# Seven tiles of the first graph layer's product among the edge-counting products, in-degrees summed by chunks, and two edits of the routed loop, in a two-layer graph and expert network

## The diff under test

Seven of the ten tiles of the first layer's product with W go into the edge-counting stage: about one product of the 28 follows each window, into PSUM banks 4 to 7, and ACT copies each finished tile unscaled into h; DVE scales these seven tiles in the graph stage. The sum of the out-degrees of the last two windows goes from ACT to DVE. The in-degrees are summed in three chunks, and their spreading by PE goes behind the second and third of the twelve products. In the routed loop turn_hidden goes into the middle of raise_up, and the loads of the expert's number and ring slot go behind the first step of bring_down and are kept in registers. The second layer's routed sums are made in the output itself, with the rows of empty places left out by a bound, and the copy at the end goes.

```diff
+EARLY_TILES = 7
@@ stage_adjacency
-    FIFTH = NW // 5
+    SUMMED = [5, 10, 15, 20, 23]
...
-            dve.wait_ge(part_summed, 5 * NT)
+            dve.wait_ge(counts_placed, NW)
+            dve.tensor_reduce(parts[:, :, 5:6], st.counts[:, :, SUMMED[-1] * WIN:], AX_X, ALU.add).then_inc(part_summed, 1)
+            dve.wait_ge(part_summed, 5 * NT + 1)
             dve.tensor_reduce(st.out_deg, parts, AX_X, ALU.add)
         @block.tensor
         def _(pe):
+            steps = [(t, k) for t in range(EARLY_TILES) for k in range(KT)]
+
+            def early_products(w):
+
+                for t, k in steps[w * len(steps) // NW:(w + 1) * len(steps) // NW]:
+                    if t == 0 and k == 0:
+                        pe.wait_ge(st.graph_w_loaded, 16)
+                        pe.wait_ge(x_ready, KT)
+                    if k == 0 and t >= 4:
+                        pe.wait_ge(st.early_placed, t - 3)
+                    last = pe.matmul(st.bank[BANKS + t % 4][0:TS, :], st.turned[:, k, t * TS:(t + 1) * TS],
+                                     st.graph_w[:, k, :], start=(k == 0), stop=(k == KT - 1))
+                    if k == KT - 1:
+                        last.then_inc(made, 1)
...
                     pe.matmul(bank, zeros[:, 0:TS], zeros, start=False, stop=True,
                               skip_group_check=True).then_inc(window_summed, 1)
+                    early_products(w)
...
+                while placed < EARLY_TILES and w * KT * EARLY_TILES // NW >= KT * (placed + 1):
+                    act.wait_ge(made, placed + 1)
+                    act.copy(st.early_h[placed], st.bank[BANKS + placed % 4][0:TS, :]).then_inc(st.early_placed, 1)
+                    placed += 1
@@ stage_graph
+    SPREAD_AFTER = {1: (0, 1), 2: (2,)}
...
+            dve.wait_ge(norm_ready, 1)
+            for s in range(EARLY_TILES):
+                dve.tensor_scalar(h[s], h[s], src_norm[:, s:s + 1], None, ALU.mult).then_inc(early_scaled, 1)
...
-                    dve.tensor_reduce(by_target, st.counts.rearrange("p s n -> p n s"), AX_X,
-                                      ALU.add).then_inc(targets_summed, 1)
+                    for c, (c0, cn) in enumerate(CHUNKS):
+                        dve.tensor_reduce(by_target[:, c0:c0 + cn], st.counts[:, :, c0:c0 + cn].rearrange("p s n -> p n s"),
+                                          AX_X, ALU.add).then_inc(targets_summed, 1)
...
-                for s in range(NT):
+                for s in range(0 if i else EARLY_TILES, NT):
...
-                    if i == 0 and s == NT - 3:
-                        pe.wait_ge(targets_summed, 1)
-                        for c, (c0, cn) in enumerate(CHUNKS):
-                            pe.matmul(st.bank[4 + c][:, 0:cn], st.ones[0:TS, :], by_target[:, c0:c0 + cn],
-                                      start=True, stop=True).then_inc(row_spread, 1)
-                if i == 0:
-                    pe.wait_ge(row_ready, 3)
...
+                if i == 0:
+                    pe.wait_ge(early_scaled, EARLY_TILES)
...
+                    if i == 0 and n in SPREAD_AFTER:
+
+                        for d in SPREAD_AFTER[n]:
+                            d0, dn = CHUNKS[d]
+                            pe.wait_ge(targets_summed, d + 1)
+                            pe.matmul(st.bank[d][:, 0:dn], st.ones[0:TS, :], by_target[:, d0:d0 + dn],
+                                      start=True, stop=True).then_inc(row_spread, 1)
@@ stage_experts, stage_front
-    rt.table, rt.sums = st.table, st.sums
+    rt.table, rt.sums, rt.first_sum = (st.table, st.sums, 1) if out is None else (st.table, out, 0)
...
-                link(dve.tensor_copy(rt.row_of[:, AHEAD:AHEAD + TILES, 0], to_row))
+                link(dve.tensor_scalar(rt.row_of[:, AHEAD:AHEAD + TILES, 0], to_row, rt.first_sum - 1.0, None, ALU.add))
@@ stage_routed
+        bounds = {} if out is None else dict(bounds_check=NODES - 1, oob_is_err=False)
...
-            else:
-                sp.dma_start(out, sums[1:NODES + 1, :]).then_inc(sums_read[0], 16)
-                sp.wait_ge(sums_read[0], 16)
...
-                    in_=y[b], in_offset=None, compute_op=ALU.add).then_inc(landed[b], 16)
+                    in_=y[b], in_offset=None, compute_op=ALU.add, **bounds).then_inc(landed[b], 16)
...
-            def raise_up(g, b):
-                e, r = expert_of(pe, g), ring_of(pe, g)
+            def raise_up(g, b, e, r, between):
...
+                steps = [(h, k) for h in range(PARTS) for k in range(KT)]
+                for n, (h, k) in enumerate(steps):
+                    if n == len(steps) // 2:
+                        between()
...
                     last = pe.matmul(st.bank[DOWN[b]], ht[b][:, f, :],
                                      rt.ring[:, bass.ds(r, 1), W2_AT + f * D:W2_AT + (f + 1) * D].rearrange("p a n -> p (a n)"),
                                      start=(f == 0), stop=(f == F - 1))
+                    if f == 0:
+                        between()
...
+                    raise_up(g, 1, *odd, lambda: turn_hidden(g - 1, 0))
+                    turn(g + 1, 0, i * 16 + 32)
+                    even = []
+                    bring_down(g - 1, 0, kept(slot_even, R - 1), odd[0], lambda: even.extend(place_of(g + 1)))
```

More of the change, by code:

```diff
@@ L689, in stage_adjacency @@
 def stage_adjacency(nc, st, ar, first_weights):
-    FIFTH = NW // 5
-    zeros = ar.take(250, EC).bitcast(BF16)
+    SUMMED = [5, 10, 15, 20, 23]
+    spare = Arena(ar.whole, st.low_at, st.low_at + NCH)
+    zeros = spare.take(250, EC).bitcast(BF16)
     marks = ar.take(2 * GROUP * WIN * NT // 2, EC).bitcast(BF16).rearrange("p (u n) -> p u n", u=2 * GROUP)
-    parts = ar.take(NT * 5, TS).rearrange("p (t c) -> p t c", t=NT)
+    parts = spare.take(NT * 6, TS).rearrange("p (t c) -> p t c", t=NT)
     blank = ar.take(ROW)
@@ L704, in stage_adjacency @@
         window_summed, counts_placed, part_summed = sem("window_summed"), sem("counts_placed"), sem("part_summed")
+        x_ready, made = sem("x_ready"), sem("made")
         block = ctx.enter_context(nc.Block())
@@ L767, in _ @@
                 act.activation(st.turned[:, k, :], st.turned[:, k, :], ACT.Identity, scale=st.graph_scale[:, k:k + 1],
-                               bias=st.graph_shift[:, k:k + 1])
+                               bias=st.graph_shift[:, k:k + 1]).then_inc(x_ready, 1)
+            placed = 0
             for w in range(NW):
@@ L772, in _ @@
                          st.bank[w % BANKS][0:TS, 0:WIN * NT].rearrange("p (n s) -> p s n", s=NT)).then_inc(counts_placed, 1)
-                if (w + 1) % FIFTH == 0:
+                while placed < EARLY_TILES and w * KT * EARLY_TILES // NW >= KT * (placed + 1):
+                    act.wait_ge(made, placed + 1)
+                    act.copy(st.early_h[placed], st.bank[BANKS + placed % 4][0:TS, :]).then_inc(st.early_placed, 1)
+                    placed += 1
+                if w + 1 in SUMMED:
+                    i = SUMMED.index(w + 1)
                     act.wait_ge(counts_placed, w + 1)
-                    c0, c1 = (w + 1 - FIFTH) * WIN, (w + 1) * WIN
+                    c0, c1 = SUMMED[i - 1] * WIN if i else 0, (w + 1) * WIN
                     for s in range(NT):
                         part = st.counts[:, s, c0:c1]
-                        act.activation(part, part, ACT.Copy, accum_out=parts[:, s, w // FIFTH:w // FIFTH + 1]
-                                       ).then_inc(part_summed, 1)
+                        act.activation(part, part, ACT.Copy, accum_out=parts[:, s, i:i + 1]).then_inc(part_summed, 1)
+            while placed < EARLY_TILES:
+                act.wait_ge(made, placed + 1)
+                act.copy(st.early_h[placed], st.bank[BANKS + placed % 4][0:TS, :]).then_inc(st.early_placed, 1)
+                placed += 1
 def stage_graph(nc, st, ar, weights):
     LAYERS = GNN_LAYERS
-    h = ar.take(NT * D, TS).rearrange("p (t d) -> p t d", t=NT)
+    h = st.early_h + [ar.take(D, TS) for _ in range(EARLY_TILES, NT)]
     agg = ar.take(4 * 512).rearrange("p (b n) -> p b n", b=4)
@@ L816, in stage_graph @@
             sem("h_made"), sem("h_ready"), sem("agg_ready"), sem("agg_scaled"), sem("out_placed"))
+        early_scaled = sem("early_scaled")
         final_turned, added, summed, cast = sem("final_turned"), sem("added"), sem("summed"), sem("cast")
@@ L856, in _ @@
                 if i == 0:
-                    dve.tensor_reduce(by_target, st.counts.rearrange("p s n -> p n s"), AX_X,
-                                      ALU.add).then_inc(targets_summed, 1)
+                    for c, (c0, cn) in enumerate(CHUNKS):
+                        dve.tensor_reduce(by_target[:, c0:c0 + cn], st.counts[:, :, c0:c0 + cn].rearrange("p s n -> p n s"),
+                                          AX_X, ALU.add).then_inc(targets_summed, 1)
                     for c, (c0, cn) in enumerate(CHUNKS):
                         dve.wait_ge(row_spread, c + 1)
```

(78 more changed lines are left out.)

## The program it belongs to

```python
# layer 0, graph network
src_norm = clip(segment_sum(ones, src), 1.0) ** -0.5      # out-degree
dst_norm = clip(segment_sum(ones, dst), 1.0) ** -0.5      # in-degree
for i in range(3):
    x = (x - mean(x, 0)) * rsqrt(var(x, 0) + EPS) * gamma[i] + beta[i]
    h = x * src_norm
    agg = segment_sum(h[src], dst) * dst_norm
    x = relu(agg @ W[i] + b[i])
# experts: layer 0 takes 4 of 16 with GELU, layer 1 takes 2 of 16 with a gated unit
routed = sum over e of combine[:, e] * (act(x @ w1[e] + b1[e]) @ w2[e] + b2[e])
out = x + routed + shared(x)
```

## Where the time went without the edit

| | |
|---|---|
| time, median of 3 runs | 2489.71 us (2486.22 to 2492.75) |
| the profiled execution | 2487.18 us, span 2485.1 us |
| PE busy | 2205.3 us, 89% of the span |
| DVE busy | 1001.1 us, 40% |
| ACT busy | 513.2 us, 21% |
| POOL busy | 286.9 us, 12% |
| mean granted TensorE clock | 0.962 of full |

### Profiler output for the unedited kernel

The page is one execution under the profiler, slowest core; times in us unless marked ns, Lnnn a source line. Parts: engine busy times, 40 slices in busy tenths (PEclk is TensorE's granted clock), DMA queues, the critical chain, the costliest instruction groups (busy, mean ns, idle before and its releaser), DMA issues. The chain is left out here.

```text
span 2485.1 us, 26904 instructions
## 1 busy us (share of the span) xinstructions
PE 2205.3 (89%) x7344; PEld 1258.0 (51%) x7345; DVE 1001.1 (40%) x2721; ACT 513.2 (21%) x900; POOL 286.9 (12%) x317
## 2 busy tenths in 40 slices
PE   5998979999989988884998899989899898799996
PEld 3444435444454454442543388834488644445553
DVE  7967874302035321222043464311355223634443
ACT  1112221110113022222110254211243112202111
POOL 1200000000000144441200000000000100013332
PEclk9999999999999999997999999989999899899998
DMA  4003000000004267666001000020000103048684
GB/s 119 1 0 112 1 1 17 0 17 0 0 1 135 64 146 167 151 151 151 1 0 59 0 1 1 1 92 0 1 1 1 39 0 127 12 152 274 194 259 115
DMA packets 77265, 159.34 MB, mean 64 GB/s; under 512 B 9133, under 2 KB 20440, under 8 KB 77116
## 3 DMA queue, kind: packets, MB, share of 16 engines
q1 hardware_dynamic: 59516, 115.62, 14.1%
q0 software_dynamic: 17664, 42.64, 8.7%
HBM read 122.06 MB, written 38.74 MB: 65 GB/s over the span
## 5 line engine op out<-in xcount | busy, mean ns | idle before, releaser
L1812 PE MATMUL bank<-arena 125*125 125x257 f32 x1600 | 355.7, 383 | 4.7 <-DVE arena L1731 4.7
L1812 PEld LDWEIGHTS bank<-arena 125*125 125x125 f32 x1600 | 302.2, 189 | 60.4 <-DVE arena L1731 6.3
L2057 PE MATMUL bank<-arena 128*128 x832 | 250.4, 451 | 25.5 <-issue 14.0
L937 PE MATMUL bank<-arena 125*128 125x500 f32 (+1 forms) x720 | 253.0, 512 | 2.3 <-ACT arena L957 2.3
L2057 PEld LDWEIGHTS bank<-arena 128*128 128x128 f32 x832 | 156.6, 194 | 140.8 <-issue 81.4
L1627 PE MATMUL bank<-arena 128*125 128x512 f32 x480 | 211.1, 600 | 8.7 <-DMA arena<-in_L_gnn_W 8.7
L465 PE MATMUL bank<-arena 128*125 128x512 f32 x480 | 213.9, 595 | 2.2 <-PEq L307 1.1
L2075 PE MATMUL bank<-arena 128*128 x360 | 175.3, 616 | 37.7 <-ACT arena L2103 29.8
L937 PEld LDWEIGHTS bank<-arena 125*128 125x128 f32 x720 | 135.6, 189 | 120.0 <-issue 110.1
L2149 DVE TENSOR_TENSOR arena<-bank,arena 128x384 f32<-128x384 f32 (+1 forms) x104 | 51.6, 497 | 307.7 <-PE bank L2057 306.6
L1790 ACT ACTIVATE arena<-arena 125x625 f32<-125x625 f32 x160 | 134.5, 901 | 102.4 <-DVE arena L1731 102.2
(11 more groups left out here) (324 smaller groups left out, 2178.7 us busy)
## 6 DMA issues: line engine op xcount, KB each, us to landing
arena<-in_L_ffn_expert_w SPq DMA_DIRECT2D x16, 1536.0 KB
arena<-in_L_ffn_re_w SPq DMA_DIRECT2D x32, 512.0 KB, 6.4
arena<-in_L_ffn_expert_w SPq DMA_DIRECT2D x16, 768.0 KB, 10.6
arena<-in_L_mix_Wqkv SPq DMA_DIRECT2D x6, 1024.0 KB, 16.4
arena<-in_L_ffn_expert_b SPq DMA_DIRECT2D x16, 384.0 KB
token_rows<-arena SPq DMA_DIRECT2D x2, 2500.0 KB
token_sums<-arena SPq DMA_DIRECT2D x20, 250.0 KB
arena<-in_L_gnn_W SPq DMA_DIRECT2D x1, 4096.0 KB, 12.8
```

The lines of the kernel that those rows point to most:

```text
L937: last = pe.matmul(st.bank[4 + n % 4][:, 0:cn], h[:, s, f * P:(f + 1) * P], st.counts[:, s, c0:c0 + cn], start=(s == 0), stop=(s == NT - 1))
L1812: return pe.matmul(st.bank[n % OUTS][0:TS, 0:ONCOL], prob[:, u % 2, s, j * TS:(j + 1) * TS], st.slots[:, head + 1, s, :], start=(s == 0), ...
L2057: last = pe.matmul(st.bank[UP[b][h]][:, 0:WP], xt[b][:, k, :], rt.ring[:, bass.ds(r, 1), k * W + h * WP:k * W + (h + 1) * WP].rearrange("p ...
```

## Measured

Change in run time: -1.6%.

The changed kernel takes 2450.39 us (2448.19 to 2451.07) against 2490.36 us of the kernel before: 40.0 us less, ratio 0.984 with a 95% interval of 0.9823 to 0.9857. The profiled executions took 2450.89 and 2487.18 us; their spans differ by 36.3 us (2485.1 to 2448.9), and that is what the traces can account for.

A forecast was written before the change was run, and what follows sets the result against it. The prediction saw room on PE in the counting, where DVE and PE alternate, and PE's waits in the routed loops. Gains of 15 + 11 + 8 + 10.5 = 44.5 us from 2489.7 gave 2445 us, range 2424 to 2466.

The forecast's parts named there:

- The weight products: Edge counting: seven moved tiles, 25.6 us, leave the graph stage; 12 us show in the counting, a net gain of 13.
- the way to slower: Products lengthen counting by 25.6 us, PE waits some 20 for in-degrees, middle turn holds the loops: about 2502 us; slower 0.04.
- The end of the counting and the in-degrees: Counting's end and long products: shorter sum gives back about 4 us; PE waits 2 to 3 at the fifth product.
- the whole graph part: Counting and graph stage together: moved weight products, shorter sum and moved in-degrees gain about 15 us.
- The second loop: Second routed loop: the middle turn removes PE's wait for hidden values and late weight load, 0.4 us over 28 tiles, 11 us.
- The first loop: First routed loop, 48 tiles: similar waits, but POOL's adds and their landings often hold it; 8 us taken.
- The end: Kernel's end: output copy issued at 2473.67 of a span of 2485.1; without it about 10.5 us go.

## Looking back

### Why the prediction was right in the sum and wrong in four of its steps

The forecast was 2445 us, 44.5 less than before; the kernel took 2450.39, 40.0 less. **The main cause of the gain is time that left TensorE's path in three places: seven tiles of weight products moved among the counts (10.5 us: with all ten tiles made in the graph stage again, the graph part took 526.5 us and not 516.1), the new order of TensorE in the routed loops (17.1 us: with the old order put back they took 284.3 and 265.1 us, with the change 276.0 and 256.3), and the copy at the end (5.8 us: with it put back 18.6 us passed from TensorE's last product to the end, and not 12.7).**

- **The weight products.** The forecast let 12 of their 25.6 us show in the counting, by the waits of PE there (18.9 us for DVE). In the traces 14.4 showed, and 1.9 more behind the last count, so part of the lengthening that the forecast named as the way to slower did come. The wrong step was to take the sum of PE's waits as room: 10.7 of the 18.9 us lay in the middle of a window, and a product at a window's end reaches only the wait at the head of the next (5.4 us before, 1.0 after). PE's waits for DVE stayed (18.9 to 17.6 us), and DVE's for PE rose from 22.8 to 37.9. With all tiles put back the graph part was 10.5 us longer, where 13 had been forecast.
- **The end of the counting and the in-degrees.** Forecast were 4 us from the shorter sum of out-degrees and a stall of 2 to 3 us at the fifth long product. The sum brought 2.8 (last count to first product 5.6 us before, 2.8 in the run with all tiles put back). The stall was 0.73, though from the first long product to the end of the graph stage the changed kernel took 1.8 us longer in all (343.1 to 344.9). That the whole graph part gained 14.2 us, forecast 15, is in part luck: the tiles and the sum brought less than forecast, the in-degrees cost less.
- **The second loop.** Forecast: 0.4 us a tile, 11 us. It gained 9.2 between first and last product, by the mechanism named: TensorE's wait for the copied hidden values fell from 11.1 us to 0.8. With the turn of the hidden values in the middle of raise_up alone, and the register loads as before, the loop took 252.3 us, within the 252.2 to 256.3 of the traces with both. The mechanism and its size held.
- **The first loop.** Forecast were 8 us, from the same wait there. Between first and last product it gave 5.6, to the next layer norm 4.1; with 281.6 and 284.3 us in two traces with the old order and 275.5 to 278.0 in four with the new, the size is not known better than 4 to 9 us. The step that failed is the carrying over: with the turn alone the first loop took 284.0 us. The wait for the hidden values fell from 16.4 to 6.0 us, but waits for gathered rows and weights rose by 15.5. Only with the late loads as well did it come to 276.0, and there the wait fell only to 10.7 us while bring_down broke off behind its first step for 15.6 us. Why the loads gain there after the turn does not, with the transfers the same, was not taken apart further.
- **The late loads were left out of the forecast.** Alone they made the kernel slower than before (2496.98 us, ratio 1.004): behind the wait for the hidden values the sequencer loads with an idle array, some 0.55 us a tile in the second loop (14.4 us in 26 waits). The turn is what takes that wait away early enough there.
- **The end.** Forecast were 10.5 us: everything from the issue of the copy to the end. The stretch from TensorE's last product to the end fell by 6.5 (19.3 to 12.7). The step failed as the copy covered something: POOL's drain, 4.80 us in both kernels, ran beside the copy's landing and now stands alone at the end. With the copy put back the drain lay beside it again.
- **Not foreseen, and not shown to be the change's:** 3.2 us less from the layer norm ahead of the second experts to their routed loop (130.6 to 127.4). Runs with that part as changed had 127.3 to 130.7. TensorE's wait there for the gate's weights took 4.81 us before, 3.27 in the changed kernel and 4.98 with the late loads alone, so it differs between executions.

### What to carry to other kernels

What a removed step is worth is the time to the next thing that the end waits for: look what ran beside it (here a drain of 4.8 us under a copy of 9.7) before its whole length is booked. Work put among the products of two engines that hand buffers to each other met only the waits at the place where it was put; read where they lie, not their sum. And register loads cost TensorE nothing where its sequencer ran ahead of the array, but some 0.55 us a tile where an unfulfilled wait stood just ahead of them: free the wait first, then move the loads.

### What was not expected of the hardware

The last bring_down of the changed kernel ran at a lower clock: six passes in 4.53 us, where the kernel before needed 2.84 for its last:

```profile
2463.03 2.84 PE L2075 MATMUL bank<-arena 128*128 x6 [1.13 <-ACT arena L2103]
```

The stretches of the changed kernel and of the kernel before (us, busy us of PE, PEld, DVE, ACT, POOL with counts, granted clock, DMA share, GB/s):

```profile
2431.00:2436.50 5.50, 4.53 (x6) 1.65 (x6) 0.00 (x0) 0.53 (x2) 2.65 (x3) 0.69 0.48 76
```

```profile
2461.00:2466.00 5.00, 3.71 (x10) 1.37 (x9) 0.23 (x1) 1.06 (x2) 2.05 (x3) 1.00 0.20 11
```

The granted clock was 0.69 in the mean of that stretch (passes of 1061 ns beside the usual 592, so for a while the 1.2 GHz level). It cost 1.7 us. TensorE had waited 1.38 us for the hidden values and 0.76 for their copy, but with the copy at the end put back it waited as long (1.37 and 0.76 us) and its passes took 592 ns. In the run in which VectorE waits for the last landing they took up to 1057 ns again. What brought the clock down in these two executions is open.

POOL's drain is no fixed cost of a stage's end. In the changed kernel it took 41 ns in the counting stage and 34 in the graph stage, in which POOL had no other work, 4.97 us at the end of the first routed loop and 4.80 at the end of the second.
